# Gate logits as four partial products, turned by TensorE instead of VectorE

### What is the reference?

```python
x = x + gnn(layernorm(x), adj)            # 3 layers: matmuls and a GRU cell
xf = layernorm(x).reshape(-1, 128)        # 8192 rows
H = gelu(xf @ W1 + b1)                    # 128 -> 512
probs = softmax(H @ Wg + bg)              # 512 -> 8
assign = argmax(probs)
out = sum_e where(assign == e, probs[:, e] * (H @ Wd[e] + bd[e]), 0)
x = x + out
```

### What does the change do?

Before, the gate product is 16 matmuls: for each of the four chunks of hidden units, four column tiles of 32 take a quarter of the group's columns each, and the chunks add up in PSUM. VectorE turns the 128x128 result in blocks of 32 and adds the bias. After, it is 4 matmuls of 512 columns: column tile k takes chunk k for the whole group, and the four partial products stay apart, 32 partitions each. ScalarE copies the 128x512 bank to SBUF with the bias on the first eight partitions (zero on the rest), TensorE turns the copy in four 128x128 transposes into bank pX, and VectorE adds the four parts in one reduction there, which gives the logits. The tanh on ScalarE comes behind the new copy. The two banks of the expert stage change places, and a few waits follow.

```diff
--- before.py
+++ after.py
@@ -85,7 +85,7 @@
         wg_sb = sb("wg_sb", [P, KC, CT])
         wd_sb = sb("wd_sb", [P, E * KC * P])
         bd_bc = sb("bd_bc", [P, E * P])
-        bg_bc = sb("bg_bc", [P, E])
+        bg_col = sb("bg_col", [P, 1])
         bi, bh = sb("bi", [P, 3]), sb("bh", [P, 3])
         bsum = sb("bsum", [P, 3])
 
@@ -106,7 +106,7 @@
         shift_by = sb("shift_by", [P, QUAD, GR])
 
         ids = sb("ids", [P, GRAPHS], i32)
-        lgT = sb("lgT", [P, 2, GR, CT])
+        lgT = sb("lgT", [P, NT])
         lg4 = sb("lg4", [P, 2, GR, E])
         sh, mt = (sb(n, [P, 2, GR, E]) for n in ("sh", "mt"))
         oh = sb("oh", [P, 2, GR + 1, E], bf16)
@@ -173,8 +173,8 @@
         diff_ok, zd_ok, htlo_ok, x0lo_ok, x0lo_first = (
             sem(n) for n in ("diff_ok", "zd_ok", "htlo_ok", "x0lo_ok", "x0lo_first"))
 
-        g_bn, g_mv, g_rstd, g_xn, g_t, g_xhi, g_xlo, g_w1, g_h, g_lg, g_lgT = (
-            sem("g_" + n) for n in ("bn", "mv", "rstd", "xn", "t", "xhi", "xlo", "w1", "h", "lg", "lgT"))
+        g_bn, g_mv, g_rstd, g_xn, g_t, g_xhi, g_xlo, g_w1, g_h, g_lg, g_lgT, g_pick = (
+            sem("g_" + n) for n in ("bn", "mv", "rstd", "xn", "t", "xhi", "xlo", "w1", "h", "lg", "lgT", "pick"))
         g_dve, g_sh, g_oh, g_th, g_rk, g_prob, g_pos, g_out, g_pdve, g_place, g_base = (
             sem("g_" + n) for n in ("dve", "sh", "oh", "th", "rk", "prob", "pos", "out", "pdve", "place", "base"))
         g_xn_act, g_shift = sem("g_xn_act"), sem("g_shift")
@@ -284,11 +284,11 @@
             sp.dma_start(w1raw[:], W1[:, :]).then_inc(ffn_in, 16)
             sp.dma_start(wd_sb[:].rearrange("p (e k c) -> p e k c", e=E, k=KC),
                          Wd.rearrange("e (k p) c -> p e k c", p=P)).then_inc(ffn_in, 16)
-            sp.wait_ge(padded, 1)
+            sp.wait_ge(padded, 2)
             sp.dma_start(wg_sb[:, :, 0:E], Wg.rearrange("(k p) e -> p k e", p=P)).then_inc(ffn_in, 16)
             sp.dma_start(b1c[:], b1.rearrange("(k p) -> p k", p=P), allow_slow_non_contiguous=True).then_inc(ffn_in, 16)
             sp.dma_start(bd_bc[:], bd.rearrange("e c -> (e c)").partition_broadcast(P)).then_inc(ffn_in, 16)
-            sp.dma_start(bg_bc[:], bg.partition_broadcast(P)).then_inc(ffn_in, 16)
+            sp.dma_start(bg_col[0:E, :], bg.rearrange("(e o) -> e o", o=1)).then_inc(ffn_in, 16)
 
             sp.wait_ge(c_gp, 8)
             sp.dma_start(sorted_rows[E * REGION:E * REGION + P, :], padrow[:]).then_inc(pad_ok, 16)
@@ -329,6 +329,7 @@
             nc.gpsimd.memset(ident[:], 0.0).then_inc(c_id, 1)
             nc.gpsimd.memset(ones[:], 1.0).then_inc(c_msk, 1)
             nc.gpsimd.memset(wg_sb[:], 0.0).then_inc(padded, 1)
+            nc.gpsimd.memset(bg_col[:], 0.0).then_inc(padded, 1)
             nc.gpsimd.memset(oh[:, :, GR, :], 0.0).then_inc(c_msk, 1)
             pool.wait_ge(c_id, 1)
             nc.gpsimd.affine_select(out=ident[:], in_=ident[:], compare_op=ALU.not_equal, fill=1.0, base=0,
@@ -593,14 +594,19 @@
                     pe.wait_ge(g_h, s * KC)
                     hold(pe, g_lgT, s - 1)
                     for k in range(KC):
-                        quarter = HT[:, (s - 1) % 2, k, :].rearrange("p (g q t) -> p q g t", g=GR, q=P // CT)
-                        for q in range(P // CT):
-                            last = nc.tensor.matmul(pAG[q * CT:(q + 1) * CT, 0:P], wg_sb[:, k, :], quarter[:, q, :, :],
-                                                    start=(k == 0), stop=(k == KC - 1), tile_position=(0, q * CT))
+                        last = nc.tensor.matmul(pAG[k * CT:(k + 1) * CT, :], wg_sb[:, k, :], HT[:, (s - 1) % 2, k, :],
+                                                start=True, stop=True, tile_position=(0, k * CT))
                     last.then_inc(g_lg, 1)
                 if inside(s, GROUPS):
                     hold(pe, g_h, s * KC)
                     hidden(s % 2, (2, 3), g_w1)
+                if inside(s - 1, GROUPS):
+
+                    pe.wait_ge(g_lgT, s)
+                    hold(pe, g_lg4, s - 1)
+                    for j in range(GR):
+                        last = nc.tensor.transpose(pX[:, j * P:(j + 1) * P], lgT[:, j * P:(j + 1) * P], ident[:])
+                    last.then_inc(g_pick, 1)
                 if inside(s - 2, GROUPS):
 
 
@@ -668,11 +674,11 @@
                     turned_rows(s + 1)
                 if inside(s - 1, SGROUPS):
 
-                    o = (pX, pAG)[(s - 1) % 2]
+                    o = (pAG, pX)[(s - 1) % 2]
                     if s - 1 == 0:
                         pe.wait_ge(tab_ok, 1)
                     if s - 1 == 1:
-                        pe.wait_ge(g_lgT, GROUPS)
+                        pe.wait_ge(g_lg4, GROUPS)
                     if s - 1 == EARLY_SG:
                         pe.wait_ge(tab_ok, 2)
                     pe.wait_ge(e_h, s * KC)
@@ -837,6 +843,10 @@
                 if s == 0:
                     turned_high(1)
                     new_state(UN - 1)
+                if inside(s - 1, GROUPS):
+                    act.wait_ge(g_lg, s)
+                    hold(act, g_pick, s - 1)
+                    nc.scalar.activation(lgT[:], pAG[:], ACT.Identity, bias=bg_col[:, 0:1]).then_inc(g_lgT, 1)
                 if inside(s - 2, GROUPS):
                     b = (s - 2) % 2
                     act.wait_ge(g_sh, s - 1)
@@ -1053,7 +1063,6 @@
                 if s == 2:
                     dve.wait_ge(x1_ok, GROUPS)
                     dve.wait_ge(tb, 3)
-                    dve.wait_ge(ffn_in, FFN_LOADS)
 
 
 
@@ -1072,11 +1081,9 @@
 
                 if route:
 
-                    dve.wait_ge(g_lg, s - 1)
-                    nc.vector.transpose(lgT[:, b, :, :].rearrange("p g c -> p (g c)"), pAG[:, 0:P]).then_inc(g_lgT, 1)
+                    dve.wait_ge(g_pick, s - 1)
+                    red(lg, pX[:].rearrange("p (g k c) -> p g c k", g=GR, k=KC)[:, :, 0:E, :], AX.X, ALU.add).then_inc(g_lg4, 1)
                 if route and not place:
-                    dve.wait_ge(g_lgT, s - 1)
-                    tt(lg, lgT[:, b, :, 0:E], bg_bc[:].unsqueeze(1).to_broadcast([P, GR, E]), ALU.add).then_inc(g_lg4, 1)
                     dve.wait_ge(g_lg4, s - 1)
                     red(mx[:, b, :], lg, AX.X, ALU.max).then_inc(g_dve, 1)
                 if place:
@@ -1084,9 +1091,6 @@
                     dve.wait_ge(g_rk, s - 2)
                     tt(rk[:, d, :, :], pF[:, 0:GR * E].rearrange("p (g e) -> p g e", g=GR),
                        base[:].unsqueeze(1).to_broadcast([P, GR, E]), ALU.add).then_inc(g_place, 1)
-                if route and place:
-                    dve.wait_ge(g_lgT, s - 1)
-                    tt(lg, lgT[:, b, :, 0:E], bg_bc[:].unsqueeze(1).to_broadcast([P, GR, E]), ALU.add).then_inc(g_lg4, 1)
                 if route and place:
                     dve.wait_ge(g_lg4, s - 1)
                     red(mx[:, b, :], lg, AX.X, ALU.max).then_inc(g_dve, 1)
@@ -1251,7 +1255,7 @@
                 if inside(s - 1, SGROUPS):
 
                     b, r = (s - 1) % 2, (s - 1) % RING
-                    o = (pX, pAG)[b]
+                    o = (pAG, pX)[b]
                     if s >= 3:
                         dve.wait_ge(e_out[b], landed(s - 3, 2))
                     if s - 1 == 0:
```

### What did one profiled run look like?

One profiled execution on the slowest core, in us unless ns is written; L12 is line 12 of the kernel. 1 busy time (PEld: TensorE's weight loads), 2 busy tenths in 40 slices (PEclk: granted clock), 3 DMA queues, 4 the chain that ended last, 5 costly groups with the idle time before them and its releaser, 6 DMA issues.

```text
span 519.5 us, 10543 instructions
## 1 busy us (share of the span) xinstructions
PE 482.3 (93%) x3234; PEld 404.7 (78%) x3234; DVE 381.5 (73%) x1187; ACT 323.6 (62%) x560; POOL 374.4 (72%) x363
## 2 busy tenths in 40 slices
PE   4799999999999999999999999989688999999890
PEld 3578888888888888888888767767476899999780
DVE  4788768788888797878887999987647455566441
ACT  3566896767976769777787767775344344444410
POOL 2479997689979899887876557777755666555572
PEclk9999999999999999999999999999999999999996
DMA  8889000000000000000000001112432332221110
GB/s 210 239 229 246 1 1 0 1 1 1 2 0 2 0 1 1 2 2 0 1 1 0 2 6 54 54 54 75 106 96 74 105 99 79 77 75 55 40 48 0
DMA packets 37317, 26.50 MB, mean 51 GB/s; under 512 B 6140, under 2 KB 33920, under 8 KB 37264
## 3 DMA queue, kind: packets, MB, share of 16 engines
q1 hardware_dynamic: 31344, 16.91, 12.6%
q0 software_dynamic: 4320, 8.53, 4.8%
q10 hardware_dynamic: 1600, 0.40, 0.4%
HBM read 16.69 MB, written 9.59 MB: 51 GB/s over the span
## 4 chain that ended last, share of the span: by engine, by line
PE 81%; DVE 8%; issue 2%; DMA 2%; ACT 2%; SPq 1%; DVEq 1%; POOL 0%; POOLq 0%; ACTq 0%
PE bank L449 18%; PE bank L451 17%; PE bank L450 17%; PE bank L649 12%; PE bank L472 4%; PE bank L486 4%; PE bank L485 3%; PE bank L598 2%; PE bank L643 1%; PE bank L527 1%; DMA adj_i<-in_adj_dram 1%; PE bank L563 1%; DVE xn L914 1%; DMA sorted_rows<-xrow,pos 1%; DVE xn L893 1%
## 5 line engine op out<-in xcount | busy, mean ns | idle before, releaser
L827 ACT ACTIVATE adj_i<-bank,b1c 128x512 f32<-128x512 f32 (+1 forms) x136 | 91.2, 684 | 90.9 <-PE bank L451 90.3
L431 POOL DMA_INDIRECT out_dram<-cand,home x71 | 70.2, 988 | 42.3 <-DVE cand L1269 25.5
L362 POOL TENSOR_TENSOR diff<-hT,n_sb 128x512 f32<-128x512 f32 x48 | 76.3, 1591 | 10.9 <-ACT n_sb L755 10.9
L420 POOL DMA_INDIRECT sorted_rows<-xrow,pos x64 | 62.0, 969 | 28.8 <-issue 27.6
L649 PE MATMUL bank<-wd_sb,adj_i 128*128 x568 | 69.3, 277 | 2.9 <-DVE r_sb L1265 1.6
L649 PEld LDWEIGHTS bank<-wd_sb,adj_i 128*128 128x128 f32 x568 | 65.8, 192 | 5.2 <-issue 5.2
L364 POOL TENSOR_TENSOR diff<-z_sb,diff 128x512 f32<-128x512 f32 x48 | 63.4, 1322 | 3.8
L449 PE MATMUL bank<-ag_hi,wf_hi 128*128 128x512 f32 x144 | 61.1, 424 | 3.1 <-DVE ag_lo L985 1.6
L449 PE MATMUL bank<-hT_hi,w_hi 128*128 128x512 f32 (+1 forms) x136 | 58.9, 433 | 2.1 <-DVE hT_lo L1238 1.7
L449 PE MATMUL bank<-hT_hi,whh_hi 128*128 128x512 f32 x144 | 59.2, 411 | 0.0
L451 PE MATMUL bank<-hT_hi,whh_lo 128*128 128x512 f32 x144 | 57.3, 398 | 0.0
(11 more groups left out here) (173 smaller groups left out, 1118.6 us busy)
## 6 DMA issues: line engine op xcount, KB each, us to landing
adj_i<-sorted_rows SPq DMA_DIRECT2D x71, 66.0 KB
xrow<-in_x_dram SPq DMA_DIRECT2D x16, 256.0 KB, 3.5
adj_i<-in_adj_dram SPq DMA_DIRECT2D x16, 256.0 KB, 4.1
out_dram<-cand,home POOLq DMA_INDIRECT x71, 2.3
sorted_rows<-xrow,pos POOLq DMA_INDIRECT x64, 2.3
sorted_rows<-padrow SPq DMA_DIRECT2D x9, 66.0 KB
bd_bc<-in_L_ffn_bd_dram SPq DMA_DIRECT2D x1, 512.0 KB, 3.7
w1raw<-in_L_ffn_W_dram SPq DMA_DIRECT2D x1, 256.0 KB, 4.3
```

The costliest lines, as they stand in the source:

```text
L362: nc.gpsimd.tensor_tensor(diff[:, b, :], hT[:, g, :], n_sb[:, b, :], ALU.subtract).then_inc(diff_ok, 1)
L420: nc.gpsimd.indirect_dma_start(out=sorted_rows, out_offset=bass.IndirectOffsetOnAxis(ap=pos[:, g, j:j + 1], axis=0), in_=xrow[:, g * GR + ...
L431: nc.gpsimd.indirect_dma_start(out=h_out, out_offset=bass.IndirectOffsetOnAxis(ap=home[:, s - 1, j:j + 1], axis=0), in_=yo[:, b, j, :], in ...
L827: nc.scalar.activation(HT[:, hb, k, 0:n], HB[k][:, 0:n], ACT.Gelu, bias=b1c[:, k:k + 1]).then_inc(done, 1)
```

### How long did it take before?

| what | before |
|---|---|
| median of 3 runs | 521.62 us (521.25 to 521.68) |
| profiled execution, its own time | 521.25 us |
| its span in the trace | 519.5 us |
| TensorE busy | 482.3 us (93%) |
| VectorE busy | 381.5 us (73%) |
| GpSimd busy | 374.4 us (72%) |
| ScalarE busy | 323.6 us (62%) |
| mean granted TensorE clock | 0.988 |
| gate products, 512 instructions, first and last start | 296.4 and 373.8 us |
| granted clock, 370 to 380 us | 0.83 |

### What did the forecast say?

The prediction took TensorE to bound the gate stage: about 0.4 us more a group, 6.5 us over 16 groups, less about 4.5 us taken up by waits, so 2 us slower at 523.6 us, range 520.6 to 528.5 us.

### What happened to the run time?

The edit cost 0.63% of the run time.

| | before | after |
|---|---|---|
| median | 521.48 us (521.25 to 521.68, 4 runs) | 525.38 us (524.7 to 526.6, 4 runs) |
| ratio, 95% interval | | 1.0063 [1.0039, 1.0088] |
| profiled execution, its own time | 521.25 us | 524.47 us |
| its span | 519.5 us | 522.7 us |
| TensorE busy | 482.3 us | 489.6 us |

What follows compares the result with a forecast made beforehand.

Steps and rivals of the forecast that it cites:

- The sizes of the work: Gate stage: product stays near 0.95 us, four transposes take 0.49 us, TensorE gains about 0.4 us a group; copy 0.60 us.
- The danger that each tile's two halves would block the others: Gate product: column tiles might not overlap in long instructions; product about 2 us, kernel about 532 us.
- What the idle time took up: Scatter pace and waits late in the gate stage absorb about 4.5 us of the 6.5 us added to TensorE.
- the prediction's own terms (0.96 + 0.30 us, four times): GpSimd's back-to-back scatters, put at 5.1 us a group, slower than TensorE's new period of about 5.0 us.
- VectorE's wait of 2.27 us: Gate stage's end: VectorE waits for the early sorted rows, which shift about 1 us; the wait absorbs added work.
- the step that counted this wait: Last gate product: its 2.82 us wait for VectorE's transpose absorbs added work, as the new product can run ahead.
- the price of the copy: ScalarE, gate stage: one 128x512 copy of 0.60 us fits a gap of 1.10 us.
- Only the tanh comes later: ScalarE, gate stage: the copy fits its gap and delays nothing but the tanh.
- The rival, 520 us by losing the stalls and the low clock: Last two groups: TensorE, freed from VectorE, loses stalls and the low clock behind; 520 us; faster by over 0.2%: chance 0.17.

### Why was the prediction right in its direction and short in its size?

The prediction had the kernel 2 us slower, at 523.6 us, in a range of 520.6 to 528.5 us. It measured 525.38 us: slower by 3.9 us, inside the range.

**The main cause is TensorE's added work in the gate stage.** TensorE is the bound there, and four 128x128 transposes per group lengthen a group's period from 4.63 to 5.03 us. Adding nothing but four such transposes to the kernel before, with nobody waiting for them, gave a period of 5.05 us and 525.99 us, 1.0073 times the kernel before on that chip; the whole change, run again on another chip, took 524.85 us and 1.0067 times the kernel before there. Taking three of the four out of the changed kernel brought the period to 4.71 us and the time to 520.68 us (ratio 0.9997). The second cause is the copy on ScalarE ahead of the tanh. In spans of profiled executions that all had a stretch of low clock at the start of the expert stage, the kernel before took 519.5 us, the changed one with the tanh ahead of the copy 521.6 us, and the changed one 522.7 us: 2.1 us stay with TensorE's work, net of what the idle time takes up, and 1.1 us come from the copy ahead of the tanh. These are single executions. The two parts don't simply add either: taking three transposes out gave back 0.70% of the time by the ratios (in its profile 1.6 us of it lie in the expert stage and are not theirs), and moving the tanh in one step 0.45%, together more than the 0.67% that the change cost.

**The sizes of the work were right.** About 0.4 us more per group was forecast and 0.40 measured; the copy took 0.69 us where 0.60 was forecast. The four column tiles overlap in long instructions as in short ones: 8 instructions of 512 columns took 1.00 us where 32 of 128 took 1.01. The danger that each tile's two halves would block the others, with 532 us, did not come; that figure was also under its own terms, as 1 us more in each of 16 products is 16 us on top of 523.6 us. On transposes, the Trainium skill ("TensorE: Matmul & The Clock Gate", Part 4: PE-mode transpose) says that TensorE's full transpose writes to PSUM, so that a copy must follow, and gives about 275 ns for one of 128x128 in bf16 inside a kernel. These are f32, and the trace has 273 ns for one, but four in a row cost 0.44 us of the chain; VectorE's sum reads them in PSUM, which takes the place of such a copy.

**What the idle time took up came out as forecast in sum, by other waits in part.** The prediction took about 4.5 us off 6.5 us of added work, since the early sorted rows come at GpSimd's pace and since the product no longer waits for VectorE. With the tanh ahead of the copy, 2.1 of 6.4 us reached the end of the span, so 4.3 were taken up. From one product to the one eight groups later the added work cost its full 3.2 us. Ahead of the product of group 1, 0.4 us were due and the mark came 0.4 us earlier (it spreads over 302.26 to 302.70 us between runs); in the three groups around the table of the early blocks (VectorE's list of the blocks that the early part of the expert stage reads) 1.2 us were due and 0.2 came; from the product of group 12 to the expert stage 1.6 were due, and the stretch became 0.9 us shorter.

GpSimd did set the pace of the scatters, 5.05 us a group before and after. By the prediction's own terms (0.96 + 0.30 us, four times) it is 5.04 us and not 5.1, hardly slower than TensorE's new 5.03. The first read of sorted rows was issued at 361.09 us instead of 360.45, so rows shift by 0.6 us where about 1 was forecast, and VectorE's wait of 2.27 us for them was filled. TensorE's wait of 1.63 us in front of the product of group 14, which was on the chain, is gone as well. The wait of 2.82 us in front of the last product gave nothing: the chain passed it by, through VectorE's list from the sorted rows to the winners (from 371.62 to 374.34 us before, from 375.06 to 377.51 us after), and TensorE now waits 1.80 us for VectorE's sum and 0.45 us for the winners in its place. So the step that counted this wait was wrong, and that the sum fits is in part luck. The freedom of the product does matter in the changed kernel: made to wait until VectorE has summed the group before, it took 529.35 us, 4.5 us more, but that wait holds the copy and the transposes too and is longer than the old one.

**The step that failed is the price of the copy, put at nothing.** "Only the tanh comes later" was true of busy time and wrong for the chain. In one step, just ahead of the table of the early blocks, VectorE's list is the chain for 8 us, and the tanh starts it, in the kernel before as well. The copy, which has to wait for the gate product, pushes that tanh back. With the tanh ahead of the copy in this step alone the group-12 product started 0.92 us sooner and the kernel took 522.03 us, 1.0022 times the kernel before [0.9995, 1.0049]; in all steps but the last, 522.84 us (ratio 1.0024); the change itself, 524.85 us (1.0067). Of those 2.0 to 2.8 us the traces show 0.9 to 1.1 as the earlier tanh, and single runs at like mean clock differ by 1.2 to 1.7 us; the rest is that the low clock was there in fewer of these runs, and why stays open. With the tanh moved, what is left of the slowdown isn't clear of noise. The 13.9 us that VectorE waited for the tanh over the stage are mostly slack: moving the tanh in all steps took them to 3.4 us and left the period at 5.03 us, and moving it in one step left 12.8 us of them and was no slower.

**The rival, 520 us by losing the stalls and the low clock, did not come.** The stall moved behind the last product and the low clock stayed in the profiled execution: from 377.65 to 381.3 us the granted clock was 0.54 of full speed, near the lower of the engine's two levels (1.2 of 2.4 GHz), after TensorE had been idle for 1.80 and 0.45 us. The kernel before shows 0.53 from 374.45 to 378 us. Some runs of the change seem to have been without it: three of ten had a mean clock of 0.992 and took 523.1 to 523.6 us, the others 0.982 to 0.989 and 524.6 to 526.5 us. Even those three are not at 520 us.

### What carries over to other kernels?

A transpose moved to an engine that bounds the stage costs its full time in every step in which that engine is the chain (here 3.2 us over eight groups), whatever it saves on an engine that only fills its slack; at the stage's end, where another engine's list was the chain, the same work cost less or nothing. Before a new instruction is put into a gap on a third engine, look for the one step in which the instruction behind it starts the chain: a wait of 1 us there cost about 1 us, and the same wait in the other steps nothing that the runs show. A wait is worth removing only if the chain passes through it: the longest one here, 2.82 us, was beside the chain. What a removed wait gives is to be read together with the next wait for the same engine, and with the clock behind the stall.

### What did the runs show of the hardware?

- Four column tiles of 32 overlap as well in 8 long instructions (512 columns, 1.00 us) as in 32 short ones (128 columns, 1.01 us). The Trainium skill ("TensorE: Matmul & The Clock Gate", Why this matters for your kernels) says that matmuls in distinct column tiles run concurrently, and gives a gain of 2.38 times for three such tiles of 512 columns; the trace agrees that they overlap, with 8 instructions of 605 ns each in 1.06 to 1.07 us.
- Behind the same two waits of TensorE, 1.80 and 0.45 us, the profiled execution of the change had a granted clock of 0.61 from 378 to 382 us, and that of the change with the tanh moved in one step had 1.00 there, which made about 1.5 us of difference: less than the whole change cost, and more than the earlier tanh gave in the same two traces.
